# First-tile loads of a three-layer factor interaction kernel: asked by two engines, the spread in one transfer, gathers of sample pairs

### What does this kernel compute?

```python
e = jnp.stack([tbl_0[ids[:, 0]], ..., tbl_38[ids[:, 38]]], axis=1)   # (1024, 39, 16)
x0 = xk = e
for idx, (W, b) in enumerate(params):                   # three layers, 128 outputs each
    z = jnp.einsum('bhd,bkd,hks->bsd', x0, xk, W) + b[None, :, None]
    z = jax.nn.relu(z)
    if idx != n_layers - 1:
        xk = z[:, :64, :]                               # left for the next layer
        direct.append(z[:, 64:, :])
    else:
        direct.append(z)
z = jnp.sum(jnp.concatenate(direct, axis=1), axis=-1)   # (1024, 256)
h = jnp.concatenate([z, dense_ctx], axis=1)
h = jnp.maximum(h @ W_top1 + b_top1, 0.0)               # 272 -> 512 -> 256 -> 1
h = jnp.maximum(h @ W_top2 + b_top2, 0.0)
return h @ W_top3
```

### What was edited?

Each gather now takes one of every two samples for eight fields, where it took all 32 samples of four fields: still 10 gathers of 128 rows for each tile, but after two of them a partition holds two neighbouring samples of a field side by side, and the stores to DRAM write pieces of 128 B instead of 64 B, in four transfers instead of three (56 stored rows instead of 59). For tile 0, ScalarE asks for the three left factors, the six loads of the stacked chunk X, and, right after it has stored layer 0's output, for the spread of x1. The five slices of tile 0, and those of tile 1, are asked for in one transfer each (`spread_whole`). In SyncE's program the slices of tile 0 come before the save of tile 1, the rotation of tile 1 before the loop and without the slices behind it, and the save of tile 2 before step 1.

```diff
--- before.py
+++ after.py
@@ -23,9 +23,12 @@
 TILES = BATCH // BT
 
 
-QUAD = P // BT
+EIGHT, SIDE = 8, 2
 PADDED = 40
-FETCHES = PADDED // QUAD
+BLOCKS = PADDED // EIGHT
+FETCHES = BLOCKS * SIDE
+PAIR = SIDE * DIM
 FETCH_SLOTS = 4
 
 
@@ -36,7 +39,7 @@
 MAIN_ROWS = REP0 * FIELDS
 MORE_ROWS, MORE_DELTA = 11, 17
 ROWS0 = MAIN_ROWS + MORE_ROWS
-SAVED_ROWS = 59
+SAVED_ROWS = 56
 
 ROW_PARTS = ((0, 0, 32, REP0), (96, 32, FIELDS - 32, REP0))
 
@@ -291,60 +294,81 @@
 
         block = ctx.enter_context(nc.Block())
 
+        def ask_left(eng, t, rows, h, m, reps):
+            src = bass.AP(x0_dram, (t * SAVED_ROWS + h) * COLS, [[COLS, m], [0, reps], [1, COLS]])
+            eng.dma_start(x0_left[rows, :], src).then_inc(left_landed, 16)
+
+        def ask_more_left(eng, t):
+            src = bass.AP(x0_dram, t * SAVED_ROWS * COLS, [[COLS, MORE_ROWS], [1, COLS]])
+            eng.dma_start(x0_left[MAIN_ROWS:ROWS0, :], src).then_inc(left_landed, 16)
+
+        def ask_x(eng, t):
+            for q in range(3):
+                rows = slice(q * X_ROWS, (q + 1) * X_ROWS)
+                src = bass.AP(x0_dram, (t * SAVED_ROWS + X_LEFT) * COLS, [[COLS, X_B], [0, X_A], [1, COLS]])
+                eng.dma_start(x_left[rows, :], src).then_inc(x_left_landed, 16)
+                src = bass.AP(x0_dram, (t * SAVED_ROWS + X_RIGHT) * COLS, [[COLS, X_B], [COLS, X_A], [1, COLS]])
+                eng.dma_start(x_right[rows, :], src).then_inc(x_right_landed, 16)
+
+        def ask_x1(eng, t):
+            eng.wait_ge(x1_saved, 16 * (t + 1))
+            src = bass.AP(x1_dram, t * HALF * COLS, [[NJ * COLS, C], [0, R], [1, NJ * COLS]])
+            eng.dma_start(x1_spread[:].rearrange("p j n -> p (j n)"), src).then_inc(x1_landed, 16)
+
+        def slices_landed(t, i):
+
+            return (slice_landed[t][0], 16) if t < 2 else (slice_landed[t % 2][i], 16 * (t // 2 + (i == 0)))
+
         @block.sync
         def _(sp):
             def save_x0(t):
 
                 slot = t % FETCH_SLOTS
                 sp.wait_ge(rows_gathered[slot], 16 * FETCHES * (t // FETCH_SLOTS + 1))
-                for row, p, k, n in ((0, 0, 0, FETCHES), (FIELDS + QUAD, 0, 1, 4), (FIELDS + 1, BT, 0, 1)):
+                for row, p0, p1, k, n in ((0, 0, P, 0, BLOCKS), (PADDED, P // EIGHT, P, 0, 1),
+                                          (PADDED + EIGHT - 1, 0, P, 1, 1), (SAVED_ROWS - 1, 0, P // EIGHT, 2, 1)):
                     dst = bass.AP(x0_dram, (t * SAVED_ROWS + row) * COLS,
-                                  [[DIM, P - p], [QUAD * COLS, n], [1, DIM]])
-                    sp.dma_start(dst, gathered[p:P, slot, k:k + n, :]).then_inc(x0_saved[t % 2], 16)
+                                  [[PAIR, p1 - p0], [EIGHT * COLS, n], [1, PAIR]])
+                    src = gathered[p0:p1, slot, SIDE * k:SIDE * (k + n), :].rearrange("p (k e) d -> p k (e d)", e=SIDE)
+                    sp.dma_start(dst, src).then_inc(x0_saved[t % 2], 16)
 
             def rotate_x0(t):
-                sp.wait_ge(x0_saved[t % 2], 48 * (t // 2 + 1))
+
+                sp.wait_ge(x0_saved[t % 2], 64 * (t // 2 + 1))
                 for g in range(GROUPS[0]):
                     if t > 0:
                         sp.wait_ge(made[0, g], t)
                     c0, n = chunks_of(0, g)[0], len(chunks_of(0, g))
                     for p, h, m, reps in ROW_PARTS:
                         rows = slice(p, p + m * reps)
-                        if g == 0:
-                            src = bass.AP(x0_dram, (t * SAVED_ROWS + h) * COLS, [[COLS, m], [0, reps], [1, COLS]])
-                            sp.dma_start(x0_left[rows, :], src).then_inc(left_landed, 16)
+                        if g == 0 and t > 0:
+                            ask_left(sp, t, rows, h, m, reps)
                         src = bass.AP(x0_dram, (t * SAVED_ROWS + h + c0) * COLS,
                                       [[COLS, m], [CH0 * COLS, reps], [1, n * COLS]])
                         sp.dma_start(x0_rot[rows, c0:c0 + n, :].rearrange("p c n -> p (c n)"), src).then_inc(
                             rot_landed[g], 16)
-                    if g == 0:
-                        src = bass.AP(x0_dram, t * SAVED_ROWS * COLS, [[COLS, MORE_ROWS], [1, COLS]])
-                        sp.dma_start(x0_left[MAIN_ROWS:ROWS0, :], src).then_inc(left_landed, 16)
+                    if g == 0 and t > 0:
+                        ask_more_left(sp, t)
                     src = bass.AP(x0_dram, (t * SAVED_ROWS + MORE_DELTA + c0) * COLS, [[COLS, MORE_ROWS], [1, n * COLS]])
                     sp.dma_start(x0_rot[MAIN_ROWS:ROWS0, c0:c0 + n, :].rearrange("p c n -> p (c n)"), src).then_inc(
                         rot_landed[g], 16)
                 if t > 0:
                     sp.wait_ge(half_made[0, X], t)
-                for q in range(3):
-                    rows = slice(q * X_ROWS, (q + 1) * X_ROWS)
-                    src = bass.AP(x0_dram, (t * SAVED_ROWS + X_LEFT) * COLS, [[COLS, X_B], [0, X_A], [1, COLS]])
-                    sp.dma_start(x_left[rows, :], src).then_inc(x_left_landed, 16)
-                    src = bass.AP(x0_dram, (t * SAVED_ROWS + X_RIGHT) * COLS, [[COLS, X_B], [COLS, X_A], [1, COLS]])
-                    sp.dma_start(x_right[rows, :], src).then_inc(x_right_landed, 16)
+                    ask_x(sp, t)
 
             def spread_x0(t, slices):
                 for i in slices:
-                    if t >= 2:
-                        sp.wait_ge(slice_made, SLICE_NUMBER[t, 2, i] + 1)
+                    sp.wait_ge(slice_made, SLICE_NUMBER[t, 2, i] + 1)
                     src = bass.AP(x0_dram, (t * SAVED_ROWS + i) * COLS, [[0, C], [NI * COLS, R], [1, COLS]])
                     sp.dma_start(x0_spread[:, t % 2, i, :], src).then_inc(slice_landed[t % 2][i], 16)
 
+            def spread_whole(t):
+                src = bass.AP(x0_dram, t * SAVED_ROWS * COLS, [[0, C], [NI * COLS, R], [1, NI * COLS]])
+                sp.dma_start(x0_spread[:, t, :, :].rearrange("p i n -> p (i n)"), src).then_inc(slice_landed[t][0], 16)
+
             def spread_x1(t):
-                if t > 0:
-                    sp.wait_ge(half_made[1, 4], HALVES * t)
-                sp.wait_ge(x1_saved, 16 * (t + 1))
-                src = bass.AP(x1_dram, t * HALF * COLS, [[NJ * COLS, C], [0, R], [1, NJ * COLS]])
-                sp.dma_start(x1_spread[:].rearrange("p j n -> p (j n)"), src).then_inc(x1_landed, 16)
+                sp.wait_ge(half_made[1, 4], HALVES * t)
+                ask_x1(sp, t)
 
             def spread_x2(t):
 
@@ -366,16 +390,22 @@
             sp.dma_start(wxb_sb, wxb).then_inc(w0_landed, 16)
             save_x0(0)
             rotate_x0(0)
+            spread_whole(0)
             save_x0(1)
-            for s in range(TILES + 2):
+            rotate_x0(1)
+            save_x0(2)
+            for s in range(1, TILES + 2):
                 if s + 1 < TILES:
                     rotate_x0(s + 1)
+                if s == 1:
+                    spread_whole(s)
+                elif s < TILES:
+                    spread_x0(s, (0, 1))
                 if s < TILES:
-                    spread_x0(s, (0, 1))
                     spread_x1(s)
                 if s + 2 < TILES:
                     save_x0(s + 2)
-                if s < TILES:
+                if 2 <= s < TILES:
                     spread_x0(s, (2, 3, 4))
                 if 0 <= s - 1 < TILES:
                     spread_x2(s - 1)
@@ -393,7 +423,7 @@
                     return
                 slot = t % FETCH_SLOTS
                 if t >= FETCH_SLOTS and which[0] == 0:
-                    pool.wait_ge(x0_saved[t % 2], 48 * ((t - FETCH_SLOTS) // 2 + 1))
+                    pool.wait_ge(x0_saved[t % 2], 64 * ((t - FETCH_SLOTS) // 2 + 1))
                 for k in which:
                     pool.indirect_dma_start(gathered[:, slot, k, :], None, table,
                                             bass.IndirectOffsetOnAxis(idx[:, t * FETCHES + k:t * FETCHES + k + 1], 0)
@@ -875,7 +905,7 @@
                     if layer == 0:
                         act.wait_ge(x_left_landed if g == X else left_landed, 48 * (t + 1))
                     else:
-                        act.wait_ge(slice_landed[t % 2][g], 16 * (t // 2 + 1))
+                        act.wait_ge(*slices_landed(t, g))
                     if held is not None:
                         if held[1:] in IN_HALVES:
                             act.wait_ge(half_made[held[1:]], count_half(held + (0 if held[1:] == (0, X) else HALVES - 1,)))
@@ -986,6 +1016,11 @@
             nc.scalar.copy(wx[:], wxa_sb).then_inc(wx_high, 1)
             act.wait_ge(wx_low, 1)
             nc.scalar.copy(wx[64:2 * X_ROWS, :], wxa_sb[64:2 * X_ROWS, :]).then_inc(wx_done, 1)
+            act.wait_ge(x0_saved[0], 64)
+            for p, h, m, reps in ROW_PARTS:
+                ask_left(act, 0, slice(p, p + m * reps), h, m, reps)
+            ask_more_left(act, 0)
+            ask_x(act, 0)
```

(5 more changed lines are left out.)

### What did one profiled run look like?

The page is one execution under the profiler, slowest core; times in us unless marked ns, Lnnn a source line. Parts: engine busy times, 40 slices in busy tenths (PEclk is TensorE's granted clock), DMA queues, the critical chain, the costliest instruction groups (busy, mean ns, idle before and its releaser), DMA issues.

```text
span 1239.7 us, 13444 instructions
## 1 busy us (share of the span) xinstructions
PE 1169.7 (94%) x4176; PEld 784.6 (63%) x4176; DVE 1134.7 (92%) x810; ACT 830.2 (67%) x958; POOL 1042.4 (84%) x483
## 2 busy tenths in 40 slices
PE   0468999999999999999999999999999999999998
PEld 0145666666666666767666666766766666676765
DVE  2268999999999999999999999999999999899985
ACT  1146866777777776667776776776677767767753
POOL 6657999999999988889999998889999999756762
PEclk9779999999999999999999999999999999999999
DMA  7878887778887987687888887878887898776410
GB/s 216 153 167 196 181 181 181 174 173 172 183 176 166 187 177 165 146 187 165 177 187 173 182 166 164 172 163 177 181 184 163 171 184 175 168 158 141 117 41 1
DMA packets 136958, 204.32 MB, mean 165 GB/s; under 512 B 77426, under 2 KB 83110, under 8 KB 124342
## 3 DMA queue, kind: packets, MB, share of 16 engines
q1 hardware_dynamic: 120270, 188.68, 70.4%
q10 hardware_dynamic: 6376, 12.14, 3.4%
q0 software_dynamic: 10240, 2.64, 2.3%
HBM read 191.13 MB, written 12.26 MB: 164 GB/s over the span
## 4 chain that ended last, share of the span: by engine, by line
PE 64%; DVE 17%; issue 8%; DMA 5%; POOL 2%; ACT 2%; SPq 1%; DVEq 0%; ACTq 0%; POOLq 0%
PE z L452 20%; PE z L464 8%; PE z L479 8%; PE z L466 8%; DVE prod L704 8%; PE z L489 5%; PE z L491 5%; PE z L501 5%; DVE half_lo L728 5%; DVE half_prod L714 4%; DMA x_spread<-x_dram 3%; POOL gathered L398 2%; DMA x_dram<-x 1%; PE z L524 1%; PE z L535 1%
## 5 line engine op out<-in xcount | busy, mean ns | idle before, releaser
L409 POOL TENSOR_TENSOR lo<-prod,hi 128x2048 fp32r<-128x2048 f32 x159 | 734.4, 4619 | 97.9 <-ACT hi L899 73.1
L704 DVE TENSOR_TENSOR prod<-x_slice,x_spread 128x2048 f32<-128x2048 f32 x224 | 510.8, 2281 | 20.0 <-DMA x_spread<-x_dram 12.9
L452 PE MATMUL z<-prod,w_sb 128*128 128x512 f32 x896 | 411.8, 600 | 49.2 <-DVE prod L704 49.2
L398 POOL DMA_INDIRECT gathered<-table,idx x320 | 307.8, 962 | 80.7 <-issue 67.6
L899 ACT CAST hi<-prod 128x2048 fp32r<-128x2048 f32 x160 | 305.0, 1906 | 67.8 <-DVE prod L704 65.8
L452 PEld LDWEIGHTS z<-prod,w_sb 128*128 128x128 f32 x896 | 172.2, 193 | 219.0 <-issue 207.5
L911 ACT CAST half_hi<-half_prod 128x1024 fp32r<-128x1024 f32 x192 | 194.8, 1015 | 170.3 <-DVE half_prod L714 152.1
L464 PE MATMUL z<-hi,w_lo 128*128 128x512 f32 x640 | 256.9, 401 | 16.2 <-ACT hi L899 16.2
L728 DVE TENSOR_TENSOR half_lo<-half_prod,half_hi 128x1024 fp32r<-128x1024 f32 x192 | 233.7, 1217 | 23.6 <-ACT half_hi L911 23.3
L466 PE MATMUL z<-hi,w_hi 128*128 128x512 f32 x640 | 254.5, 398 | 0.0
L714 DVE TENSOR_TENSOR half_prod<-x_slice,x_spread 128x1024 f32<-128x1024 f32 x192 | 235.7, 1228 | 3.3
(11 more groups left out here) (51 smaller groups left out, 460.1 us busy)
## 6 DMA issues: line engine op xcount, KB each, us to landing
x_spread<-x_dram SPq DMA_DIRECT2D x64, 1024.0 KB, 7.2
x_spread<-x_dram SPq DMA_DIRECT2D x160, 256.0 KB, 6.1
x_rot<-x_dram SPq DMA_DIRECT2D x32, 768.0 KB
x_rot<-x_dram SPq DMA_DIRECT2D x32, 384.0 KB
x_dram<-x ACTq DMA_DIRECT2D x64, 128.0 KB, 4.4
x_left<-x_dram SPq DMA_DIRECT2D x96, 80.0 KB
x_right<-x_dram SPq DMA_DIRECT2D x96, 80.0 KB
x_left<-x_dram SPq DMA_DIRECT2D x32, 192.0 KB
```

Of the source, the lines that this page charges most:

```text
L398: pool.indirect_dma_start(gathered[:, slot, k, :], None, table, bass.IndirectOffsetOnAxis(idx[:, t * FETCHES + k:t * FETCHES + k + 1], 0)) ...
L409: nc.gpsimd.tensor_tensor(lo[:, slot], prod[:, PROD_SLOT[at]], hi[:, slot], ALU.subtract).then_inc(lo_made[layer, g], 1)
L452: mm = nc.tensor.matmul(z[layer][:], w, prod[0:rows, slot, k, :], start=(start and k == 0), stop=(stop and c == chunks[-1]))
L704: nc.vector.tensor_tensor(prod[0:ROWS0 if layer == 0 else P, slot, 0:len(chunks), :], left, right, ALU.mult).then_inc(made[layer, g], 1)
```

### What were the times without the change?

| what | value |
|---|---|
| time, median of 3 runs | 1240.73 us (1238.28 to 1241.66) |
| the profiled execution: its own time, its span | 1241.51 us, 1239.7 us |
| PE busy | 1169.7 us, 94% of the span |
| DVE busy | 1134.7 us, 92% |
| POOL busy | 1042.4 us, 84% |
| ACT busy | 830.2 us, 67% |
| DMA packets, of these under 512 B | 136958, 77426 |
| moved by DMA, mean rate | 204.32 MB, 165 GB/s |
| chain that ended last: PE, DVE, issue, DMA | 64%, 17%, 8%, 5% |
| PE idle before 100 us, 100 to 200 us, 200 to 1100 us | 62.9 us, 0.4 us, 0.5 us |

### What did the forecast say?

TensorE was taken to bound the steady part, unchanged; the gain was in the pipeline's filling, where the first product with x1 would start 10.5 us earlier: 1240.7 - 10.5 = 1230.2 us, between 1222 and 1239.

### Did it help?

Change in run time: +0.27%.

| kernel | median us | lowest to highest | runs |
|---|---|---|---|
| before | 1239.86 | 1236.57 to 1243.47 | 20 |
| after | 1242.83 | 1239.67 to 1245.43 | 20 |

The ratio is 1.0027, with a 95% interval of 1.0019 to 1.0035: the change made the kernel about 3 us slower. The profiled execution took 1243.76 us, with a span of 1241.9 us.

The account below looks back on a forecast made before the run.

Parts of the forecast that it names:

- x1 takes 11 us: Spread of x1 for tile 0: 11 us allowed beside tile 1's rotation, where a megabyte usually takes 7.2 us.
- the steady part: From 200 to 400 us: TensorE busy for 199.60 of 200 us, no change expected, nothing waits for the halved store packets.
- the first product of tile 0 and the store behind it: Layer 0 of tile 0: 3 us earlier with both queues asking, the store at about 41.5 us instead of 44.58.
- nothing on tile 0's path would wait for the slices: Fill, tile 0: the sum counted no wait for slices before layer 0's output is stored at about 41.5 us.
- the store's landing: Store of tile 0's layer 0 output: lands in 4.4 us, so x1 can be asked for at about 46 us.
- the strongest way to the other side: Tile 0's slices delay tile 1's layer 0 by 7.5 us, x1 as much: 1245 us; slower by over 0.3%: chance 0.07.

Follow-up runs that it names:

- the pairs alone: The kernel before with only the change's gathers of sample pairs and their stores in four transfers: ratio 0.9991 (0.9980 to 1.0001).

### Why was the prediction wrong?

A gain of 10.5 us was forecast, 1230.2 us, and a loss of 3 us was measured. The main cause of the loss is the single transfer with all slices of tile 0, asked for ahead of the save and rotation of tile 1: with the slices of tiles 0 and 1 asked for one by one again, at their old place, and the rest of the change kept, the kernel took 1239.99 us, 1.0006 of before (0.9992 to 1.0020), where the change as it stands took 1.0027 (1.0019 to 1.0035). With tile 1's slices alone asked for one by one it still took 1242.05 us, 1.0029 (1.0014 to 1.0044), so it is tile 0's transfer. Whether its size in one piece or its early place costs more is not shown: one transfer behind the rotation of tile 1 let X come early (37.39 us), but took its time from x1 instead, and the kernel took 1247.75 us.

The forecast gain would have been missing without the slices too. Its sum was: the store of layer 0's output goes out at 41.5 us, lands in 4.4 us, x1 takes 11 us from there, and the first product with x1 begins at 57 us instead of 67.58. After the change the store went out at 52.94 us, landed in 7.87 us, x1 took 7.53 us, and the product began at 68.39 us. With the slices one by one the same steps were 45.00 us, 8.65 us and 13.35 us, and the product began at 67.05 us: a gain of 0.5 us.

- That the steady part would not move was right. From 200 to 400 us TensorE was busy for 199.62 us after and 199.60 us before, and fewer store packets changed nothing there.
- That the first product of tile 0 and the store behind it would come 3 us earlier, with two queues asking, was wrong. The last left factor was asked for at 24.55 us instead of 25.47, and the copy of the left factor began at 33.50 us instead of 33.23: the moment of asking was not what it waited for.
- That nothing on tile 0's path would wait for the slices was the step that made a loss of it. The 1280 KB were in flight from 26.6 to 44.4 us, beside the loads of the stacked chunk X, which was copied at 45.48 us instead of 38.57; without the whole transfers it was copied at 37.64 us. So the store of layer 0's output went out at 52.94 us.
- The step that fails even without the slices is the store's landing. The forecast took the median of such stores, 4.4 us, and so had x1 asked for at 46 us. In the fill (up to tile 1's first product with x1) the store stands beside the rotation of tile 1: it took 7.4 us before the change, 7.87 us after it, and 8.65 us with the slices one by one. In the two profiles where it went out before that rotation began, with X asked for by SyncE and with everything asked for by SyncE, it landed in 3.7 and 2.9 us. Before the change it had landed at 52.0 us and SyncE asked for x1 at 53.56 us, so asking sooner had 1.6 us to give, not 7.5. With the slices one by one ScalarE asked at 53.68 us.
- The slices were named as the strongest way to the other side, with 7.5 us (1280 KB at 167 GB/s are 7.8 us) on tile 1's layer 0 and as much on x1, and given a chance of 0.07. Tile 1's first product did begin later, at 62.17 us instead of 52.62. But x1 was not stretched, and X of tile 0, which the path waited for, was not in it. So the 1245 us named there came near the 1242.83 us measured in part by luck.
- What softened the loss was the other end of the same trade: x1 itself, asked for at 60.83 us when the slices had landed, took 7.53 us instead of 14.0, so the first product with x1 came only 0.8 us later than before. Against the slices one by one, X was 7.8 us later and x1's transfer 5.8 us shorter, and the fill ended 1.5 us later.

This is the store of layer 0's output from its request to its landing, before the change (a window from 20 to 50 us) and with X asked for by SyncE (44 to 70 us):

```profile
x_dram<-x ACTq DMA_DIRECT2D x1, 128.0 KB, 7.4
```

```profile
x_dram<-x ACTq DMA_DIRECT2D x1, 128.0 KB, 3.7
```

The Trainium skill, page "DMA: Bandwidth & Descriptors", section "Queues, rings and completion order", says that a DMA engine takes the queues in turn and empties a whole packet of one before it goes to the next. If a packet of the slices, in pieces of 10 KB, holds more bytes than one of X, in pieces of 2 KB, X would by that rule get the smaller share while both are in flight; that would fit what X did (17.31 us beside the slices; copied 8 us sooner, at 37.39 us, with the slices moved behind). No record here shows in which order an engine served its queues, so neither the rule nor this reading of it is shown by these runs.

How much of the 3 us lies in the fill stays open. The two profiles differ by 0.45 us at its end and by another 1.8 us through the place where TensorE's clock fell in the last 60 us; other executions were not profiled, and how much the fill varies among them is not known. A lower clock on the whole does not explain the 3 us between the medians: averaged over the executions, the mean granted clock was 0.989 after the change and 0.988 in the 36 executions of the kernel before that were timed beside the experiments. The cost of the bulk itself does not hang on that: moving it behind the rotation of tile 1, or asking for X or for everything through SyncE, ended the fill 4.2, 6.5 and 7.6 us later than the change, and the medians were 1247.75, 1247.48 and 1248.87 us.

### What carries over to other kernels?

In a stretch where DMA is busy for 0.7 to 0.9 of the time, bringing a large transfer forward takes its time from whatever is in flight beside it; ask which load on the path that is before counting a gain. Here the slices in pieces, behind what was needed first, came out 2 us better than tile 0's in one transfer up front (1239.99 and 1242.05 us), and in one transfer right ahead of x1 they came out worse than both (1247.75 us). A transfer's median landing time over the whole kernel is no price for one in a crowded stretch: take the record of that very transfer, and see what is asked for just before it: here the same store landed in 2.9 to 3.7 us ahead of a rotation and in 7.4 to 8.7 us beside it. And before a request is moved to another engine, look at whether its data is there any sooner: here the store whose output it reads landed 1.6 us before the old request.

### What did the runs show of the hardware?

A store of 128 KB landed in 4.4 us as a median before the change. In the fill, tile 0's took 7.4 to 8.65 us in the six profiles where the rotation of tile 1 had begun before it, and 2.9 and 3.7 us in the two where it had not; beside a whole transfer of tile 1's slices, asked for 1.5 to 3.8 us before it, tile 1's took 8.96 to 12.08 us (after the change, with 4.3 us between the two, 4.2 us). A spread of 1 MB landed in 7.2 us as a median; in the fill it took 13.28 to 14.79 us with slices of tile 0 in flight beside it, 12.58 us behind a rotation in the same queue, and 7.53 us after the change, when the slices had landed. TensorE's granted clock fell in the last 60 us in three of the eight profiles and not in the other five, after a similar short wait (7.86 of 10 us busy from 1180 to 1190 us in the two below): to 0.66 from 1210 to 1220 us after the change, and not at all with the pairs alone. These are the kernel after and the pairs alone, busy time by stretch; the first number after PE, PEld, DVE, ACT and POOL is the granted clock.

```profile
1180.00:1190.00 10.00, 7.86 (x28) 4.81 (x27) 9.93 (x10) 5.39 (x6) 4.66 (x2) 1.00 0.01 2
...
1210.00:1220.00 10.00, 10.00 (x27) 6.32 (x26) 8.77 (x7) 6.92 (x7) 8.68 (x2) 0.66 0.00 0
```

```profile
1180.00:1190.00 10.00, 7.86 (x28) 4.80 (x27) 9.93 (x9) 6.48 (x9) 4.66 (x2) 1.00 0.01 2
...
1210.00:1220.00 10.00, 10.00 (x36) 6.38 (x36) 7.05 (x7) 5.42 (x5) 8.01 (x2) 1.00 0.01 2
```

Between those two profiles, the time from tile 1's first product with x1 to the last summing differed by 3.15 us, about the size of the result.
